# Linear attention over a normalised image: the mixing of a half unit moved from the start of TensorE's step to its end

## The edit

The two lines that call `mix` go from the top of TensorE's loop body to its bottom, behind the projection and the sums of the same step. The loops of the other engines, the lag of 69 steps and the buffers stay.

```diff
             for s in range(STEPS + SHIFT):
                 b, j = s // ISTEPS, s % ISTEPS
-                for k in mixes(s):
-                    mix(k)
                 if b + 1 < B and j == MEAN:
                     mean_over_group(b + 1)
...
                 if SINGLY + ACC < s < STEPS + ACC and (s - ACC) % BATCH == BATCH - 1:
                     accumulate(s - ACC - BATCH + 1, BATCH)
+                for k in mixes(s):
+                    mix(k)
```

## What the kernel has to compute

```python
qkv = jnp.einsum('bchw,oc->bhwo', x, w_qkv) + b_qkv      # x: group-normalised
qkv = qkv.reshape(b, n, HEADS, -1)
q, k, v = jnp.split(qkv, 3, axis=-1)
k = _layernorm(k, kln_w, kln_b)
v = _layernorm(v, vln_w, vln_b)
kv = jnp.einsum('bnhd,bnhe->bhde', k, v) / n
out = jnp.einsum('bnhd,bhde->bnhe', q, kv)
...
x = x + _L0_conv_ref(_gn(x), ...)
```

## Baseline

| | before |
|---|---|
| median time, 3 runs | 2222.27 us (2220.25 to 2225.74) |
| profiled execution: its own time; span of its trace | 2221.42 us; 2219.7 us |
| TensorE (PE) busy, of the span | 2144.5 us (97%) |
| VectorE (DVE) busy | 1658.5 us (75%) |
| ScalarE (ACT) busy | 1655.8 us (75%) |
| GpSimd (POOL) busy | 1429.9 us (64%) |
| TensorE busy from 400 to 1200 us, granted clock there | 799.23 of 800 us, 1.00 |
| chain that ended last, by engine | PE 81%, DVE 9%, DMA 4% |

### One profiled run, no edit

How to read it: one execution, slowest core, us unless ns; L and a number is a source line. 1 busy time by engine, 2 the same in 40 slices (tenths; PEclk the granted TensorE clock), 3 DMA queues, 4 the chain that set the end, 5 groups by cost and what they waited for, 6 DMA issues and landing times.

```text
span 2219.7 us, 62640 instructions
## 1 busy us (share of the span) xinstructions
PE 2144.5 (97%) x25916; PEld 1083.6 (49%) x25916; DVE 1658.5 (75%) x2251; ACT 1655.8 (75%) x2650; POOL 1429.9 (64%) x2066
## 2 busy tenths in 40 slices
PE   3899899999999999999999999999999999999989
PEld 2444445455544555545555455455554455554544
DVE  6899888886888768887788868888688876666610
ACT  4677777777777777777777777777777777777745
POOL 1688866666666666666666666666666666666610
PEclk7999999999999999999999999999999999999999
DMA  8233157763666547674576645676466653443335
GB/s 337 72 102 106 57 164 219 218 202 121 210 218 221 181 136 217 217 220 156 161 227 211 218 131 183 216 222 199 123 210 210 219 179 128 133 130 125 111 141 200
DMA packets 205228, 391.33 MB, mean 176 GB/s; under 512 B 19344, under 2 KB 20624, under 8 KB 204944
## 3 DMA queue, kind: packets, MB, share of 16 engines
q1 hardware_dynamic: 203520, 385.95, 54.5%
q10 hardware_dynamic: 1424, 1.38, 0.2%
HBM read 253.04 MB, written 134.22 MB: 174 GB/s over the span
## 4 chain that ended last, share of the span: by engine, by line
PE 81%; DVE 9%; DMA 4%; issue 2%; POOL 2%; ACT 1%; SPq 1%; POOLq 0%; ACTq 0%; DVEq 0%
PE prod L852 15%; PE prod L854 15%; PE prod L853 15%; PE blend L887 10%; PE blend L888 9%; PE blend L889 9%; PE acc L870 6%; DVE kv L683 3%; DVE sigma L691 3%; DVE stats L631 2%; DMA out<-o_sb 1%; DMA ring<-in_x 1%; DMA xa<-in_x 1%; DMA xs<-in_x 1%; POOL ring L386 1%
## 5 line engine op out<-in xcount | busy, mean ns | idle before, releaser
L683 DVE TENSOR_TENSOR kv<-prod,bias 128x960 f32<-128x960 f32 x512 | 591.4, 1155 | 260.7 <-PE acc L870 140.3
L507 ACT ACTIVATE sq<-kv 128x960 f32<-128x960 f32 x512 | 514.5, 1005 | 347.4 <-DVE kv L683 293.5
L852 PE MATMUL prod<-w_hi,ring 128*128 128x480 f16 x2048 | 750.1, 366 | 21.2 <-POOL ring L386 18.4
L854 PE MATMUL prod<-w_hi,ring 128*128 128x480 f16 x2048 | 749.5, 366 | 1.4 <-issue 1.4
L853 PE MATMUL prod<-w_lo,ring 128*128 128x480 f16 x2048 | 749.5, 366 | 0.0
L691 DVE TENSOR_REDUCE sigma<-sq 128x64 f32<-128x960 f32 x512 | 587.4, 1147 | 148.6 <-ACT sq L507 146.9
L402 POOL TENSOR_TENSOR kv<-kv,sig_kv 128x512 f32<-128x512 f32 x512 | 543.2, 1061 | 89.2 <-DVE sig_kv L697 87.8
L386 POOL TENSOR_TENSOR ring<-xa,ring 128x512 f16<-128x512 f32 x448 | 520.3, 1161 | 0.0
L391 POOL TENSOR_TENSOR kv<-sigma,eps_h 128x64 f32<-128x64 f32 x512 | 167.9, 328 | 506.4 <-ACT sigma L513 503.9
L525 ACT ACTIVATE o_sb<-blend,shift,out_scale 128x512 f32<-128x512 f32 x480 | 367.4, 766 | 56.3 <-PE blend L889 27.7
L887 PE MATMUL blend<-ring,m_hi 128*128 128x512 f16 x1024 | 390.0, 381 | 4.6 <-DVE m_lo L719 2.7
(11 more groups left out here) (135 smaller groups left out, 1046.0 us busy)
## 6 DMA issues: line engine op xcount, KB each, us to landing
out<-o_sb SPq DMA_DIRECT2D x480, 256.0 KB, 3.7
xs<-in_x SPq DMA_DIRECT2D x448, 256.0 KB, 3.6
xa<-in_x SPq DMA_DIRECT2D x224, 512.0 KB, 4.5
ring<-in_x SPq DMA_DIRECT2D x16, 1024.0 KB, 18.5
out<-xs SPq DMA_DIRECT2D x32, 256.0 KB, 2.0
ring<-in_L_conv_w_qkv ACTq DMA_DIRECT2D x1, 768.0 KB
ring<-in_tables ACTq DMA_DIRECT2D x1, 190.0 KB
tab<-in_tables ACTq DMA_DIRECT2D x1, 128.0 KB
```

The lines of the kernel that those rows point to most:

```text
L507: nc.scalar.activation(sq[:, :].rearrange("p (t h j) -> p t h j", t=GT, j=J), kv[:, s % KVS, :, :, 0:J], ACT.Square).then_inc(squared, 1)
L683: dve.tensor_tensor(kv[:, s % KVS, :, :, 0:J], prod[:, 2 * (s % 2):2 * (s % 2) + 2, 0:KV].rearrange("p t (h j) -> p t h j", j=J), bias[:, ...
L852: pe.matmul(o, hi, w_hi[:, a, :], start=a == 0, stop=False)
L854: ins = pe.matmul(o, lo, w_hi[:, a, :], start=False, stop=a == HALVES - 1)
```

## Timing with the edit

New time over old: 1.182, so slower.

| | before | changed |
|---|---|---|
| median time | 2224.01 us (4 runs, 2220.25 to 2225.96) | 2625.78 us (4 runs, 2623.69 to 2627.41) |
| ratio, 95% interval | | 1.182 (1.1805 to 1.1835) |
| span of the trace | 2219.7 us | 2622.0 us |
| granted clock of TensorE, mean | 0.992 | 0.946 |
| distance of two batches of sums, mean | 16.47 us | 20.01 us |

The last row is worked out from the starts of the first and the last batch in the timeline: (2124.2 - 279.1) / 112 before, (2522.1 - 280.4) / 112 changed. The 112 distances grew by 3.54 us each, 397 us, which is the whole loss of 402 us but for 5: it lies in the steps in which images are mixed, and neither the start nor the tail of the kernel takes part.

A forecast was written before the change was run, and what follows sets the result against it. The prediction took TensorE to bound the kernel, busy 799 of 800 us between 400 and 1200 us. Its terms summed as 2222 + 255 + 35 + 7 = 2519 us; it predicted 2515 us, range 2440 to 2585.

The forecast's parts named there:

- the chain that causes the wait: Mixing's end, ScalarE's evacuation, roots behind it, scaling of v, batch of sums: 4.6 us, with about 2.3 us of projection to fill it.
- the largest term: TensorE ahead of the batches of sums: a stall of 2.3 us in each of 111 batches, 255 us.
- the chain that closes: Sums in step s need v scaled after roots behind the evacuation of the half unit mixed at step s-1's end; 4.6 us.
- The size of the wait: TensorE's stall ahead of the sums, steps 69 to 509: 2.3 us in each of 111 batches, 255 us.
- The low part of y, late in steps without a batch: Low part ends 3.5 us behind the evacuation's start; 0 to 0.3 us more lost in the other three steps, about 35 us.
- The start of an image: Each image's start adds about 1 us; 7 us in the sum.
- three terms of waiting: Stalls ahead of the batches 255 us, losses in the other three steps 35 us, starts of images 7 us.

## Review

### Why the prediction missed: the main wait was right, the clock was not in the sum

The forecast was 2515 us in a range of 2440 to 2585, against 2224 us before; measured were 2625.78 us. The direction, the chain that causes the wait and the largest term were right; the loss was 402 us where 291 had been forecast.

- **What bounds the kernel, and the chain that closes.** The forecast said that TensorE bounds the kernel, that its order stays the same round the loop, and that ScalarE's evacuation, which stands ahead of the roots, would wait for the end of TensorE's step, so that each batch of sums finds its scaled v late. That is the main cause, and it is shown: with mixing left at the start of the step, and only ScalarE's evacuation made to wait for the next half unit, the kernel took 2626.95 us, as long as the changed one. With the evacuation put behind the roots, TensorE's wait fell from 2.21 to 1.58 us a batch and the time to 2421.26 us.
- **The size of the wait.** Forecast: 2.3 us in each of 111 batches, 255 us. Measured: TensorE idle ahead of the sums for 250.2 us in 113 batches, 6.1 before: 244 us. The chain from the mixing's end by way of ScalarE and GpSimd to the sums, put at 4.6 us, took 4.51 in the trace. The forecast also took 34.4 us in the kernel before for waits of the batches; they were waits of weight loads, and the batches' matmuls had waited 6.1 us. No term of the sum rests on that reading.
- **The low part of y, late in steps without a batch.** The forecast held that GpSimd's low part would come up to 0.3 us late for the projection in the other three steps of four, 35 us in all. Measured: about 1 us (matmuls waiting for it 19.3 us, 18.4 before). This term was too large: the projection's weight loads did wait for the low part, 89.8 us against 21.7, but while the matmuls ahead of them still ran.
- **The start of an image.** Forecast: 1 us each, 7 in all. Measured: 24 us, 13.5 for the copy of a matrix by ScalarE and 10.5 for the masked sums by VectorE, each 7 times. This term was too small: the copy stands in ScalarE's loop behind the evacuation too, and with the evacuation put behind the roots and the high part the two waits fell to 8.0 and 0.6 us.
- **The clock: the term that was left out.** The forecast's sum adds waits alone to the time before and so leaves every matmul its old time; in the kernel before the granted clock stood at 1.00 in these stages. In the changed kernel it stood at 0.95 between 400 and 1200 us: behind most batches' waits it fell to half rate, 283 us in all, while the sums end and the half unit is mixed, so that the time is on the path. From the first projection on, the matmuls at half rate stood 131 us further apart in sum than the same pairs of lines at full rate in the same trace, idle time left out; TensorE's busy time, 137 us longer than before, agrees. With the waits filled by ten unread matmuls the clock stayed at 1.00 and the kernel took 2518.08 us, 108 us less. This is the step that failed: idle time of the bounding engine was priced only by its own length, and the slower matmuls behind it, 131 us, were put at nothing.

The sum with measured terms: 2224 + 244 + 24 + 1 + 131 = 2624 us, against 2625.78. Filling the waits gave back less than the 131: over 110 of the batches the stretches between projection and sums add up to 299 us with the waits filled and to 283 in the changed kernel, and 15 us still ran at half rate. The forecast's three terms of waiting were together 28 us above the measured ones (297 against 269), which hid part of the missing term.

The Trainium skill, "TensorE: Matmul & The Clock Gate", section "What's actually happening", says that a gate sets TensorE's clock by how busy the engine has lately been, at half or full rate; the trace agrees, with stretches at 1.00 and at 0.50. The Trainium skill, on the same page, section "Terms", prices the time at half rate by half its length; an estimate by it is 283 x 0.5 = 142 us, and the measured 131 us lie a little below.

### What to carry to other kernels

Moving a block within one engine's loop moves it against the loops of all the others: look at the consumer's loop, find what stands behind its wait, and follow that back to the engine that bounds the kernel. Here the order of the matmuls round the loop was the same, and a wait added on ScalarE alone cost the whole 18%. When the bounding engine gets a regular wait, price it twice, by its length and by what the clock does behind it: here 244 us of waiting brought some 131 us of slower matmuls with it.

### What the runs showed of the hardware that was not expected

With TensorE idle for about 2.2 us ahead of each batch, every 20 us, and busy otherwise, the clock fell to half 80 times, for 283 us in all. With 1.6 us of idle time every 18.2 us it fell 9 times, for 60 us, 34 of them in the setup ahead of the first step. With the wait of the changed kernel filled by matmuls that nobody reads it fell 5 times, for 15 us. The unread matmuls thus made the kernel faster, by 108 us, though they shortened no wait.
